# First attention in key and query blocks of 64: five score chunks a batch, square tiles on the diagonal, four own tokens

## The chip, the cores and the metric

One core of one Trainium2 chip. The metric is the device time of one launch in microseconds (us), the median of several runs. Engines: PE (TensorE matmuls, with PEld for its weight loads), DVE (VectorE), ACT (ScalarE), POOL (GpSimd), SP (SyncE, which issues the DMAs here).

## The reference, cut to what matters

```python
# x (4, 256, 128) is layer-normed to xn; 16 heads of 64; one key and value head for all; a null key and value in front
q = (xn @ Wq).reshape(b, n, 16, 64);  k, v = split(xn @ Wkv)
k, v = concat([nk, k]), concat([nv, v])
q = l2norm(q) * q_scale;  k = l2norm(k) * k_scale
sim = einsum('bhid,bjd->bhij', q, k) * 8 + concat([null_bias, rel_pos_bias(n)])
sim = where(triu(ones(n, n + 1), k=2), -max, sim)        # query i sees the null key and keys 0 to i
out = einsum('bhij,bjd->bhid', softmax(where(mask, sim, -max)), v)
y = layernorm(out @ Wout) * g_out
return x + ffn(y)      # ffn: a second attention (16 heads of 8), then 4 experts, the best 2 of each token
```

## The kernel before, in words

All of it is one function, `adaln_ffn`, written engine by engine: every engine has its own list of calls in a fixed order, and waits on semaphores for the others. The order of the work is therefore what the program says on each engine. Four batches of 256 tokens go through the first attention; batch 0 of the second attention begins while batch 3 of the first runs.

**Keys.** A batch has 257 keys: the null key and 256 tokens. EARLY is the null key and tokens 0 to 126, LATE is tokens 127 to 254, each 128 keys, one to a partition. Token 127 is missing from EARLY as the key of query 127, the last of the first query block, and token 255 from LATE as the key of query 255. These two "own" tokens go through a small path of their own, `extra_scores`, `extra_weights`, `weigh_extra`, whose results stand in `px`.

**Scores.** `scores(b, c)` (L1318, matmul L1334) makes six chunks a batch, c = 3g + k, of 128 keys x 1024 columns. For each half g of the head pairs, chunks k = 0, 1 are EARLY keys against all 256 queries of two head pairs, chunk k = 2 is LATE keys against queries 128 to 255 of four head pairs. The contraction is 64 long, so two heads (e = 0, 1) stand in the two row halves of the array, each with its own PSUM bank, 512 columns each. The scores lie in two buffers, so chunk n waits until the Exp of chunk n - 2 is done.

**Weights.** On ACT `weights(b, c)` (L634) turns a chunk into probabilities before normalisation with one Exp over 128 x 1024, whose bias and scale differ by partition (`key_shift`, `kin`: the key's mask and inverse norm). `extra_weights` (L641) does the same for the own tokens. On DVE `weigh(b, c)` (L967) multiplies the chunk by a table `eb` of exp(bias), which holds zeros above the causal diagonal; `weigh_extra` (L981) does it for the own tokens. `add_late(b)` (L976) adds the late chunk of the second half to the early ones, so that `sums(b, 1)` has fewer columns to read.

**Values and sums.** On PE `values(b, g)` (L1366) multiplies the chunks by the values: for each of two banks 512 early columns, 256 late ones and 4 of the own tokens, two 64-wide column tiles side by side. `sums(b, g)` (L1389, L1392) adds up the probabilities in four 32-wide column tiles. ACT copies the output out of PSUM (`evacuate`, L648). DVE makes the inverse sums (`inverse_sums`, L985 and L989, into `zin`), SP stores them to DRAM (L348) and reads them back spread over partitions (L353), and POOL multiplies the outputs by them in eight products, `normalised(b)` (L464). Then PE makes the output product, `out_product(b)` (L1399), and DVE and POOL the layer norm and the second attention's input (`stats_y` L994, `scaled_y` L1005, `x2_sums` L907 and L910, `x2_scaled` L914), which PE turns (`turn_x2`, L1419). `project2` (L1429), `round2` (L1484) and ACT's Exp L678 belong to the second attention; the experts' products (L1625) come last.

**Order on PE.** After a prologue, in which score chunks of batch 0 alternate with turning the queries (L1274 on PE, copied by ACT in L567), batch b runs as:

```python
scores(b, 2); scores(b, 3); sums(b - 1, 1); scores(b, 4); scores(b, 5)
values(b, 0); out_product(0) if b == 2; sums(b, 0); values(b, 1)
extra_scores(b + 1); scores(b + 1, 0); scores(b + 1, 1)
```

The bias tables come from DRAM ahead of that: SP stores a small table (L327) and reads it back as windows (L332) and single rows (L334, L338, L342).

Of the kernel before, what the change touches and what calls it, by code (L numbers as in the profile page):

```python
# [38 lines left out]
M = H // 2  # L39
HD = D // H  # L40
# [5 lines left out]
EARLY, LATE = slice(P + 1, KEYS), slice(1, P + 1)  # L46
GT = 3 * P
# [68 lines left out]
def adaln_ffn(nc, x_d, cols_d, rows_d, small_d, mask_d, null_d, wa_d, wb_d, out_d):  # L116
    with ExitStack() as ctx:
# [6 lines left out]
        def sem(name):  # L124
# [11 lines left out]
        mask_u8 = sb("mask_u8", [P, B, 3], U8)  # L136
        mask = sb("mask", [P, B, 3])
# [4 lines left out]
        sum_rows = sb("sum_rows", [P, 4, 32])  # L142
        later = sb("later", [P, P])
# [21 lines left out]
        eb0 = sb("eb0", [P, 2, M, S])  # L165
        eb1 = sb("eb1", [P, 2, M, P])
        ebx = sb("ebx", [2, 2, M, 2])

# [13 lines left out]
        kx = sb("kx", [P, B, 2, 2])  # L182
        keys_space = sb("keys_space", [P, 2 * B * S])
        key_shift = sb("key_shift", [P, B, 3])
# [4 lines left out]
        kvt = sb("kvt", [P, B, 3, 2 * DH])  # L189
# [4 lines left out]
        px = sb("px", [P, 2, 2, P])  # L194
        px_heads = px[:].rearrange("p b q (r x) -> p b x r q", x=32)
# [11 lines left out]
        late_sum = keys_space[:, B * S:B * S + 1024]  # L207
# [61 lines left out]
            bias_top table_ready table_stored windows_loaded_0 windows_loaded_1 windows_copied bias_loaded  # L269
            x_parts x_stat x_var x_rstd shift_x_ready xc_ready xt_done xb_ready xk_ready kv_proj kv_read ksq_ready kss_raw kss_ready kinv_ready  # L270
            kx_ready root_ln root_exp root_steps q_proj qsq_ready qss_raw qss_ready qinv_ready qn_ready q_turned qt_ready
            qk_chunk qk_x exp_done px_exp px_ready mult_done late_added pv_done z_done o_evac
# [43 lines left out]
        def _(sp):  # L316
# [12 lines left out]
            for g in range(2):  # L329
                for e in range(2):  # L330
                    src = bass.AP(tensor=table_d.tensor, offset=(8 * g + e) * TW + 1, ap=[[1, P], [2 * TW, 4], [1, S]])
                    sp.dma_start(eb0[:, e, 4 * g:4 * g + 4], src).then_inc(s[f"windows_loaded_{g}"], 16)  # L332
            src = bass.AP(tensor=table_d.tensor, offset=P, ap=[[TW, 1], [TW, 2], [2 * TW, M], [1, P]])
            sp.dma_start(eb1[P - 1:P], src).then_inc(s["bias_loaded"], 16)  # L334
            for e in range(2):
                for k in range(2):
                    src = bass.AP(tensor=table_d.tensor, offset=e * TW + P - 1, ap=[[2 * TW, 1], [2 * TW, M], [1, 1]])
                    sp.dma_start(ebx[k:k + 1, e, :, 1 - k:2 - k], src, allow_slow_non_contiguous=True).then_inc(s["bias_loaded"], 16)  # L338
            for g in range(2):
                sp.wait_ge(s[f"windows_loaded_{g}"], 32)  # L340
# [397 lines left out]
        def _(dve):  # L738
# [230 lines left out]
            def add_late(b):  # L969

                dve.wait_ge(s["mult_done"], 6 * b + 6)
                if b:
                    dve.wait_ge(s["z_done"], 2 * b)
# [783 lines left out]
```

## Time and profile before

| | |
|---|---|
| median of the runs before | 233.54 us (233.43 to 233.88, 3 runs) |
| profiled execution, its own time | 233.65 us |
| its span in the trace | 231.9 us |
| granted TensorE clock, mean over the span | 0.999 |
| PE busy | 211.6 us of the span, 91% |
| chain that ended last | PE 66%, DVE 16%, ACT 9%, issue 4%, DMA 2%, POOL 2% |

The span is the stretch of the trace from the first to the last instruction; 1.75 us of the run lie around it. The chain is followed back from the last instruction to what released each one, so its shares tell which engine the end waited for. Idle time of an engine off that chain costs nothing.

### The profile page before, as it was taken

The page shows a single profiled execution, that of the slowest core. Times are in us where ns is not written, and L with a number is a line of the kernel's source. Part 1 is how long each engine was busy: PE and PEld are TensorE (multiplying, and loading weights), DVE is VectorE, ACT ScalarE, POOL GpSimd, SP SyncE. Part 2 cuts the span into 40 slices and gives each one's busy share as a digit, 9 for nine tenths or more (in the row PEclk, how much of TensorE's full clock was granted, in tenths as well). Part 3 has the DMA queues.
Part 4 walks back from the last instruction along what each step waited for, and adds up shares of the span by engine and source line. Part 5 has one row for each costly group of instructions (what it writes and reads, how often), then busy time and mean ns, then how long its engine had stood idle before and what let it go on. Part 6 is the DMA issues. An engine that isn't in the chain of part 4 may idle for free.

```text
span 231.9 us, 4540 instructions
## 1 busy us (share of the span) xinstructions
PE 211.6 (91%) x1814; PEld 143.8 (62%) x1814; DVE 144.1 (62%) x310; ACT 118.3 (51%) x169; POOL 72.6 (31%) x137
## 2 busy tenths in 40 slices
PE   7879987979999999999998789978979999999995
PEld 6644354535345448445766557755666898999884
DVE  2889998628295597699780673553834464356424
ACT  2276777984672861465136447448465624224240
POOL 7564146503000680691182173200405040040000
PEclk9999999999999999999999999999999999999999
DMA  6920570000006107100704400000000000000000
GB/s 213 404 92 3 120 253 3 1 0 3 0 4 158 24 5 164 21 0 17 170 0 88 100 3 0 3 0 3 3 1 3 0 3 23 0 0 27 23 0 23
DMA packets 5920, 11.33 MB, mean 49 GB/s; under 512 B 792, under 2 KB 4988, under 8 KB 5132
## 3 DMA queue, kind: packets, MB, share of 16 engines
q1 hardware_dynamic: 5900, 11.06, 17.1%
q8 instruction: 14, 0.23, 0.4%
q14 instruction: 6, 0.05, 0.1%
HBM read 10.42 MB, written 0.63 MB: 48 GB/s over the span
## 4 chain that ended last, share of the span: by engine, by line
PE 66%; DVE 16%; ACT 9%; issue 4%; DMA 2%; POOL 2%; SPq 0%; ACTq 0%; DVEq 0%
PE banks L1625 14%; PE banks L1366 10%; PE banks L1334 7%; PE banks L1399 6%; PE banks L1484 5%; PE banks L1389 4%; ACT probs L634 4%; ACT probs L678 3%; PE banks L1663 3%; PE banks L1677 3%; PE banks L1488 2%; DVE qss L792 2%; PE banks L1274 2%; DMA rows<-in_rows 2%; PE banks L1429 2%
## 5 line engine op out<-in xcount | busy, mean ns | idle before, releaser
L967 DVE TENSOR_TENSOR probs<-probs,eb 128x1024 f32<-128x1024 f32 x24 | 31.1, 1336 | 3.1 <-ACT probs L634 3.0
L678 ACT ACTIVATE probs<-banks,shift 128x1024 f32<-128x1024 f32 x24 | 25.7, 1110 | 13.4 <-PE banks L1488 13.4
L634 ACT ACTIVATE probs<-banks,key_shift,kin 128x1024 f32<-128x1024 f32 x24 | 28.1, 1201 | 4.9 <-PE banks L1392 3.2
L1334 PE MATMUL banks<-qt,kT 64*128 64x512 f32 x96 | 25.9, 632 | 1.9 <-ACT probs L634 1.8
L1366 PE MATMUL banks<-probs,kvt 128*64 128x512 f32 (+1 forms) x128 | 23.3, 496 | 0.0
L464 POOL TENSOR_TENSOR o_raw<-o_raw,spread 128x256 f32<-128x256 f32 x16 | 14.2, 921 | 23.0 <-DMA spread<-softmax_inverse_sums 23.0
L1484 PE MATMUL banks<-qt 32*128 32x256 f32 (+1 forms) x256 | 13.9, 341 | 3.9 <-DVE qt L957 1.9
L1625 PE MATMUL banks<-keys_space,wb 128*128 128x256 f32 x72 | 17.3, 382 | 0.0
L1255 PE MATMUL banks<-wa,on 128*128 128x512 f32 x32 | 15.6, 605 | 1.7 <-DVE probs L800 1.2
L711 ACT ACTIVATE o_raw<-banks 128x512 f32<-128x512 f32 x12 | 7.2, 598 | 19.5 <-PE banks L1625 19.5
L1366 PEld LDWEIGHTS banks<-probs,kvt 128*64 128x64 f32 x128 | 7.8, 137 | 12.9 <-issue 12.2
L1625 PE MATMUL banks<-o_raw,wb 128*128 128x256 f32 x64 | 15.2, 381 | 0.0
L1334 PEld LDWEIGHTS banks<-qt,kT 64*128 64x128 f32 x96 | 7.6, 185 | 11.5 <-ACT probs L634 8.6
L1484 PEld LDWEIGHTS banks<-qt 32*128 32x128 f32 x256 | 9.9, 185 | 7.4 <-ACT probs L678 3.8
L1625 PEld LDWEIGHTS banks<-keys_space,wb 128*128 128x128 f32 x72 | 13.3, 190 | 1.8 <-issue 0.2
L464 POOL TENSOR_TENSOR on<-on,spread 128x256 f32<-128x256 f32 x16 | 14.4, 933 | 0.0
L711 ACT ACTIVATE on<-banks 128x512 f32<-128x512 f32 (+1 forms) x16 | 8.7, 542 | 10.5 <-PE banks L1625 10.5
L505 POOL TENSOR_TENSOR ga<-euler,ga 128x16 f32<-128x16 f32 x2 | 5.8, 2910 | 23.0 <-DVE ga L1105 23.0
L1625 PEld LDWEIGHTS banks<-o_raw,wb 128*128 128x128 f32 x64 | 12.0, 190 | 1.6
L392 POOL TENSOR_TENSOR ve_rms<-sum_sq,rms_eps 128x2 f32<-128x2 f32 (+1 forms) x6 | 1.2, 196 | 34.8 <-DVE sum_sq L910 34.8
L648 ACT COPY on<-banks 128x1024 f32<-128x1024 f32 x4 | 4.0, 1012 | 14.2 <-PE banks L1366 8.9
L648 ACT COPY o_raw<-banks 128x1024 f32<-128x1024 f32 x4 | 4.1, 1013 | 13.6 <-PE banks L1366 8.1
(229 smaller groups left out, 422.2 us busy)
## 6 DMA issues: line engine op xcount, KB each, us to landing
spread<-softmax_inverse_sums SPq DMA_DIRECT2D x8, 512.0 KB, 5.7
eb<-bias_table SPq DMA_DIRECT2D x4, 512.0 KB, 6.3
wb<-in_wb SPq DMA_DIRECT2D x1, 1842.0 KB, 9.6
wa<-in_wa SPq DMA_DIRECT2D x1, 1192.0 KB, 6.5
x<-in_x SPq DMA_DIRECT2D x1, 512.0 KB, 3.6
out<-x SPq DMA_DIRECT2D x4, 128.0 KB, 1.8
rows<-in_rows SPq DMA_DIRECT2D x1, 456.0 KB, 4.6
softmax_inverse_sums<-zin SPq DMA_DIRECT2D x16, 4.0 KB
```

The source lines that it names most:

```text
L464: last = pool.tensor_tensor(ob[b % 2][:, m], ob[b % 2][:, m], spread[:, m], ALU.mult)
L634: nc_.activation(pb[c], sc[:, 1024 * (c % 2):1024 * (c % 2 + 1)], ACT.Exp, bias=key_shift[:, b, k:k + 1], scale=kin[:, b, k:k + 1]).then_i ...
L678: nc_.activation(pb[2 * (0, 2, 1)[n] + i], pair_of(("s", b, n, i)), ACT.Exp, bias=shift2[:, 3:4]).then_inc(s["pair_act"], 1)
L711: nc_.activation(out, src if width < 512 else halves(src, 2), func, scale=scale).then_inc(s["u_act"], 1)
L967: v.tensor_tensor(p, p, w, ALU.mult).then_inc(s["mult_done"], 1)
L1255: last = mm(slot(t)[:, 512 * k:512 * (k + 1)], xb[:, b, P * i:P * (i + 1)], wa[:, A_Q + 512 * k:A_Q + 512 * (k + 1)], start=True, stop=True)
L1334: last = mm(out.rearrange("p (m i) -> p m i", m=rhs.shape[1]), lhs, rhs, start=True, stop=True)
L1366: last = mm(out, vn[:, b, part], rhs, start=(part == 0), stop=(part == 2))
L1389: last = mm(out, sum_rows[:, 2 * e + g], rhs, start=(g == 0 and e == 0 and part == 0), stop=False, skip_group_check=True)
L1399: last = mm(mb[:, S + D * t:S + D * (t + 1)], ob[b % 2][:, m, P * t:P * (t + 1)], wa[:, A_O + D * m:A_O + D * (m + 1)], start=(m == 0), st ...
L1484: mm(bank[r][:, wide * i:wide * (i + 1)], k[rows_, j, first:first + P], q[rows_, first:S], start=(i == 0), stop=False, skip_group_check=True)
L1625: last = mm(sc[:, 512 * (n % 4) + S * o:512 * (n % 4) + S * (o + 1)], wb[:, w + HID * i + P * o:w + HID * i + P * (o + 1)], part, start=(i ...
```

## The change

The blocks become 64 tokens wide. EARLY and LATE stay the same 128 keys each, but a main chunk now takes EARLY keys against queries 64 to 255 (192) and LATE keys against queries 192 to 255 (64) of two head pairs, 384 + 128 columns in each row half; there are four main chunks a batch (`MAIN = 0, 1, 3, 4`). What is left of the causal triangle, keys before token 63 against queries 0 to 63 and tokens 127 to 190 against queries 128 to 191, goes into chunk 2 for all heads, in 64x64 tiles with 64 keys on either half of the partitions. So five chunks a batch take the place of six, and tokens 63, 127, 191 and 255 are own tokens. `N` is 5, and chunk n of the whole run is kept in buffer n % 6.

Main chunks and the diagonal chunk have two sets of bias and scale, so each Exp becomes two instructions. The values of 64 keys and `kin` have to stand on the other half of the partitions too, which three DMAs and a POOL copy do. `add_late` is gone; the own tokens' probabilities are summed by two small reductions on DVE and enter the sums by one matmul of four columns. SP issues 28 small DMAs ahead of the first batch where it issued 10. The sums' row order and the heads' order are permuted to suit. The batch order on PE becomes scores 2, sums, scores 3, scores 4.

```diff
+ENDS = slice(0, P + F + 1, F)
+DIAGONALS = (P + F + 1, 0), (F + 1, P)
+MAIN = (0, 1, 3, 4)
+HEADS = [8 * e + 4 * i + c for c in range(4) for i in range(2) for e in range(2)]
...
+            for e in range(2):
+                for half in range(2):
+                    first, end = (8 * e + (e ^ half)) * TW, F * (half + 1)
+                    for j, n in ((0, F - 1), (1, F)):
+                        src = bass.AP(tensor=table_d.tensor, offset=first + F + 1, ap=[[1, n], [2 * TW, 4], [1, F]])
+                        sp.dma_start(eb_diag[end - F:end - F + n, e, j], src).then_inc(s["bias_loaded"], 16)
+                    src = bass.AP(tensor=table_d.tensor, offset=first + GT, ap=[[TW, 1], [2 * TW, 4], [1, F]])
+                    sp.dma_start(eb_diag[end - 1:end, e, 0], src).then_inc(s["bias_loaded"], 16)
+            src = bass.AP(tensor=table_d.tensor, offset=P - 1, ap=[[0, 4], [TW, H], [1, 1]])
+            sp.dma_start(eb_own[:, :, None], src, allow_slow_non_contiguous=True).then_inc(s["own_loaded"], 16)
+            for e in range(2):
+                for i in range(2):
+                    src = bass.AP(tensor=table_d.tensor, offset=(8 * e + 4 * i) * TW + P + F, ap=[[TW, 1], [TW, 4], [1, F]])
+                    sp.dma_start(eb[P - 1:P, :, e, 384 + F * i:384 + F * (i + 1)], src).then_inc(s["bias_loaded"], 16)
+            sp.wait_ge(s["windows_loaded"], 64)
+            for e in range(2):
+                for i in range(2):
+                    src = bass.AP(tensor=table_d.tensor, offset=(8 * e + 4 * i) * TW + GT, ap=[[TW, 1], [TW, 4], [1, S - F]])
+                    sp.dma_start(eb[P - 1:P, :, e, (S - F) * i:(S - F) * (i + 1)], src).then_inc(s["bias_loaded"], 16)
+            sp.wait_ge(s["ld_null"], 16)
+            sp.wait_ge(s["kv_read"], 2)
+            for part in range(2):
+                sp.dma_start(kvt[0:F, :, 3 + part, DH:], kvt[F:P, :, part, DH:]).then_inc(s["kv_copied"], 16)
+            sp.wait_ge(s["kinv_ready"], 1)
+            sp.dma_start(kin_diag[0:F], kin[F:P, :, 0:2]).then_inc(s["kin_copied"], 16)
...
-            def later_windows(g):
-                pool.wait_ge(s[f"windows_loaded_{g}"], 32)
-                pool.tensor_copy(eb1[0:P - 1, :, 4 * g:4 * g + 4], eb0[0:P - 1, :, 4 * g:4 * g + 4, 0:P]).then_inc(s["windows_copied"], 1)
+            def later_windows(half):
+                pool.wait_ge(s["windows_loaded"], 64)
+                early = eb[0:P - 1, 2 * half:2 * half + 2, :, 0:384].rearrange("p c e (m i) -> p (c e) m i", m=2)
+                late = eb[0:P - 1, 2 * half:2 * half + 2, :, 384:512].rearrange("p c e (m i) -> p (c e) m i", m=2)
+                pool.tensor_copy(late, early[:, :, :, 0:F]).then_inc(s["windows_copied"], 1)
...
-                    last = pool.tensor_tensor(ob[b % 2][:, m], ob[b % 2][:, m], spread[:, m], ALU.mult)
+                    last = pool.tensor_tensor(ob[b % 2][:, m], ob[b % 2][:, m], spread[:, 4 * (m % 2) + m // 2], ALU.mult)
...
-            def weights(b, c):
-                act.wait_ge(s["qk_chunk"], 6 * b + c + 1)
-                if b:
-                    act.wait_ge(s["z_done"], 2 * b - 1 + c // 3)
-                k = c % 3 // 2
-                nc_.activation(pb[c], sc[:, 1024 * (c % 2):1024 * (c % 2 + 1)], ACT.Exp,
-                               bias=key_shift[:, b, k:k + 1], scale=kin[:, b, k:k + 1]).then_inc(s["exp_done"], 1)
+            def weights(b, i):
+                n = N * b + i
+                act.wait_ge(s["qk_chunk"], n + 1)
+                if i and b:
+                    act.wait_ge(s["z_done"], 2 * b - 1 + i // 3)
+                elif b > 1:
+                    act.wait_ge(s["z_done"], 2 * b - 2)
+                told = halves(sc[:, 1024 * (n % 2):1024 * (n % 2 + 1)], 2)
+                kept = halves(pb[n % 6], 2)
+                if i == 2:
+                    if b == 0:
+                        act.wait_ge(s["kin_copied"], 16)
+                        act.wait_ge(s["kin_halves"], 1)
+                    parts = [(kept[:, :, w], told[:, :, w], key_shift[:, b, 3 + j:4 + j], kin_diag[:, b, j:j + 1])
+                             for j, w in enumerate((slice(0, S), slice(S, 2 * S)))]
+                else:
+                    parts = [(kept[:, :, w], told[:, :, w], key_shift[:, b, j:j + 1], kin[:, b, j:j + 1])
+                             for j, w in enumerate((slice(0, 384), slice(384, 512)))]
+                for dst, part, shift, scale in parts:
+                    last = nc_.activation(dst, part, ACT.Exp, bias=shift, scale=scale)
+                last.then_inc(s["exp_done"], 1)
...
-                part = px_heads[0:2, b % 2, 0:4]
-                v.tensor_tensor(part, part, ebx[:].rearrange("k e (g r) q -> k (e g) r q", g=2), ALU.mult).then_inc(s["px_ready"], 1)
+                v.tensor_tensor(px[:, b % 2], px[:, b % 2], ebx[:].rearrange("x e m q -> x (e m q)"), ALU.mult).then_inc(s["px_ready"], 1)
+                dve.wait_ge(s["px_ready"], b + 1)
+                for e in range(2):
+                    sums = px_sums[:, b % 2, F * e:F * (e + 1)].rearrange("p (i c) -> p c i", i=2)[:, 0:4]
+                    last = v.tensor_reduce(sums, px_heads[:, b % 2, e], AX.X, ALU.add)
+                last.then_inc(s["px_summed"], 1)
...
+                bank = [sc[:, 1024 * (n % 2) + 512 * j:1024 * (n % 2) + 512 * (j + 1)] for j in range(2)]
+                half = [slice(DH * e, DH * (e + 1)) for e in range(2)]
+                if i == 2:
+                    for j, (key, query) in enumerate(DIAGONALS):
+                        for e in range(2):
+                            by_bank = qt[half[e], b].rearrange("p (g k i) s -> p g k i s", g=2, k=2)
+                            for h in range(2):
+                                out = bank[e][half[h], S * j:S * (j + 1)].rearrange("p (i g q) -> p g i q", i=2, g=2)
+                                last = mm(out, kT[half[e], b, key:key + F], by_bank[:, :, e ^ h, :, query:query + F], start=True, stop=True, skip_group_check=True)
+                else:
+                    m = 2 * MAIN.index(i)
+                    for keys_, query, at in ((EARLY, F, 0), (LATE, S - F, 384)):
+                        for e in range(2):
+                            out = bank[e][:, at:at + 2 * (S - query)].rearrange("p (m i) -> p m i", m=2)
+                            last = mm(out, kT[half[e], b, keys_], qt[half[e], b, m:m + 2, query:S], start=(at == 0), stop=(at > 0), skip_group_check=True)
                 last.then_inc(s["qk_chunk"], 1)
...
+                diag = pb[(N * b + 2) % 6].rearrange("p (e j i g q) -> p e j g i q", e=2, j=2, i=2, g=2)
+                half = slice(0, F), slice(F, P)
+                values_of = (vn[half[0], b, 3], vn[half[1], b, 0]), (vn[half[0], b, 4], vn[half[1], b, 1])
+                for part in range(5):
+                    for k in range(2):
+                        c = 2 * g + k
+                        main = pb[(N * b + MAIN[c]) % 6]
...
+                            elif part < 4:
+                                j, h = part - 2, e ^ k
+                                out, keys_, rhs = by_pair[:, :, P * j:P * j + F], values_of[j][h], diag[half[h], e, j, g]
                             else:
-                                out, rhs = by_pair[:, :, P - 1:S:P], px_heads[:, b % 2, 2 * e + g, 2 * k:2 * k + 2]
-                            last = mm(out, vn[:, b, part], rhs, start=(part == 0), stop=(part == 2))
+                                out, keys_, rhs = by_pair[:, :, F - 1:S:F], vn[0:4, b, 2], px_heads[:, b % 2, e, c]
+                            last = mm(out, keys_, rhs, start=(part == 0), stop=(part == 4), skip_group_check=True)
...
+                for k in range(2):
+                    c = 2 * g + k
+                    main = pb[(N * b + MAIN[c]) % 6]
+                    for first, at, width in ((F, 0, S - F), (S - F, 384, F)):
+                        for t in range(4):
+                            e, i = divmod(t, 2)
+                            part = 512 * e + at + width * i
+                            mm(zb[32 * t:32 * (t + 1), first:S], sum_rows[:, c], main[:, part:part + width],
+                               start=(g == 0 and k == 0 and at == 0), stop=False, skip_group_check=True)
+                diag = pb[(N * b + 2) % 6].rearrange("p (e j i g q) -> p e i g j q", e=2, j=2, i=2, g=2)
+                for t in range(4):
+                    e, i = divmod(t, 2)
+                    ones = sum_halves[:, 32 * (2 * e + g):32 * (2 * e + g + 1)]
+                    last = mm(halves(zb[32 * t:32 * (t + 1), 0:S], 2)[:, :, 0:F], ones, diag[:, e, i, g], start=False, stop=False, skip_group_check=True)
                 if g == 1:
-                    for q in range(2):
-                        last = mm(zb[:, P * (q + 1) - 1:P * (q + 1)], px[:, b % 2, q], sum_rows[:, 0, 0:1], start=False, stop=True, skip_group_check=True)
+                    pe.wait_ge(s["px_summed"], b + 1)
+                    last = mm(zb[:, F - 1:S:F], px_sums[:, b % 2], own_query[:], start=False, stop=True, skip_group_check=True)
                 last.then_inc(s["z_done"], 1)
...
             for b in range(B - 1):
                 if b:
                     scores(b, 2)
+                    sums(b - 1, 1)
                     scores(b, 3)
-                if b:
-                    sums(b - 1, 1)
                 scores(b, 4)
-                scores(b, 5)
                 values(b, 0)
...
             scores(3, 2)
-            scores(3, 3)
             project2(0)
             sums(2, 1)
+            scores(3, 3)
             scores(3, 4)
-            scores(3, 5)
```

The change moves instructions at two places that matter later. First PE in batch 1, from the end of `values(0, 1)`. Names: `qt` queries, `kT` keys, `probs` the chunks, `keys_space` the late addition, `kvt` values, `sum_rows` and `sum_halves` columns of ones. Before:

```order
L1345 MATMUL banks<-qt,kx 2x16 x2
L1334 MATMUL banks<-qt,kT 128x512 x8
L1389 MATMUL banks<-probs,sum_rows 32x128 x4
L1389 MATMUL banks<-keys_space,sum_rows 32x128 x4
...
L1392 MATMUL banks<-sum_rows,px 128x1 x2
L1334 MATMUL banks<-qt,kT 128x512 x4
L1366 MATMUL banks<-probs,kvt 64x512 x2
L1366 MATMUL banks<-probs,kvt 64x2x128 x2
L1366 MATMUL banks<-px,kvt 64x4 x2
```

The same place now:

```order
L1395 MATMUL banks<-qt,kx 4x32 x2
L1384 MATMUL banks<-qt,kT 128x384 x2
L1384 MATMUL banks<-qt,kT 128x128 x2
...
L1378 MATMUL banks<-qt,kT 64x2x2x64 x8
L1440 MATMUL banks<-probs,sum_rows 32x192 x4
L1440 MATMUL banks<-probs,sum_rows 32x64 x4
...
L1446 MATMUL banks<-probs,sum_halves 32x2x64 x4
L1449 MATMUL banks<-own_query,px_sums 128x4
L1384 MATMUL banks<-qt,kT 128x384 x2
...
L1424 MATMUL banks<-probs,kvt 64x2x192 x4
L1424 MATMUL banks<-probs,kvt 64x2x64 x12
L1424 MATMUL banks<-px,kvt 64x8 x4
```

Three chunks instead of four stand ahead of the sums, the third in square tiles, and two again behind them; of the twelve 64-column matmuls in a `values` the last eight are square tiles.

Second DVE, from the own tokens of batch 1 to the late addition. Names: `px` own tokens, `zmx` and `zin` the sums and their inverse. Before:

```order
L981 TENSOR_TENSOR px<-px,ebx 2x4x4x2
L967 TENSOR_TENSOR probs<-probs,eb 128x1024 x3
L985 TENSOR_SCALAR zmx<-banks 128x256
L989 RECIPROCAL zin<-zmx 128x256
L967 TENSOR_TENSOR probs<-probs,eb 128x1024 x3
L976 TENSOR_TENSOR keys_space<-probs 128x1024
```

The same place now:

```order
L1027 TENSOR_TENSOR px<-px,ebx 4x64
L1031 TENSOR_REDUCE px_sums<-px 4x4x2 x2
L1023 TENSOR_TENSOR probs<-probs,eb 128x1024 x2
L1023 TENSOR_TENSOR probs<-probs,eb_diag 128x1024
L1036 TENSOR_SCALAR zmx<-banks 128x256
L1040 RECIPROCAL zin<-zmx 128x256
L1023 TENSOR_TENSOR probs<-probs,eb 128x1024 x2
```

Two reductions come ahead of the first product, and one product and the late addition go from behind the inverse sums.

## Rows read from the trace of the kernel before

**Rows 1.** The page: busy time of each engine, and the chain by engine.

```profile
PE 211.6 (91%) x1814; PEld 143.8 (62%) x1814; DVE 144.1 (62%) x310; ACT 118.3 (51%) x169; POOL 72.6 (31%) x137
...
PE 66%; DVE 16%; ACT 9%; issue 4%; DMA 2%; POOL 2%; SPq 0%; ACTq 0%; DVEq 0%
```

**Rows 2.** Windows, batch 1: PE, PEld, DVE, ACT, POOL busy, clock, DMA share, GB/s.

```profile
60.00:76.00 16.00, 15.26 (x146) 7.11 (x146) 10.53 (x10) 9.20 (x10) 0.00 (x0) 1.00 0.28 67
```

**Rows 3.** Chain of waits, batch 1: start, length, what it was.

```profile
60.66 0.39 ACT px L641
...
62.28 2.22 PE banks L1334 x8
64.50 1.01 PE banks L1389 x32
65.51 0.55 PE banks L1392 x4
...
68.53 2.91 PE banks L1366 x22
71.45 1.44 PE banks L1389 x32
...
76.75 0.40 ACT px L641
```

**Rows 4.** Timeline of PE, batch 1: start, length, instructions, idle time before.

```profile
59.84 1.99 PE L1334 MATMUL banks<-qt,kT 64*128 64x512 f32 x8
...
65.98 1.13 PE L1334 MATMUL banks<-qt,kT 64*128 64x512 f32 x4
```

**Rows 5.** Groups of ACT's Exp (busy, mean ns), and two of them in the timeline.

```profile
L634 ACT ACTIVATE probs<-banks,key_shift,kin 128x1024 f32<-128x1024 f32 x24 | 28.1, 1201 | 4.9 <-PE banks L1392 3.2 <-PE banks L1334 0.7
L641 ACT ACTIVATE px<-banks,key_shift,kin 2x32 f32<-2x32 f32 x4 | 1.6, 396 | 0.4 <-PE banks L1345 0.4
...
51.63 2.30 ACT L634 ACTIVATE probs<-banks,key_shift,kin 128x1024 f32<-128x1024 f32 x2 [0.67 <-PE banks L1334]
```

**Rows 6.** Timelines of DVE and POOL around the normalisation of batch 0, and batch 2's.

```profile
66.55 1.75 DVE L989 RECIPROCAL zin<-zmx 128x256 f32<-128x256 f32 x1
68.22 3.42 DVE L967 TENSOR_TENSOR probs<-probs,eb 128x1024 f32<-128x1024 f32 x3
...
77.55 8.47 POOL L464 TENSOR_TENSOR o_raw<-o_raw,spread 128x256 f32<-128x256 f32 x8 [22.96 <-DMA spread<-softmax_inverse_sums]
78.34 5.03 DVE L967 TENSOR_TENSOR probs<-probs,eb 128x1024 f32<-128x1024 f32 x3 [0.96 <-ACT probs L634]
...
117.72 5.71 POOL L464 TENSOR_TENSOR o_raw<-o_raw,spread 128x256 f32<-128x256 f32 x8
```

**Rows 7.** Timelines of ACT, DVE and PE ahead of batch 0's values.

```profile
46.93 1.01 ACT L567 COPY qt<-banks 128x1024 f32<-128x1024 f32 x1
...
49.19 1.01 ACT L567 COPY qt<-banks 128x1024 f32<-128x1024 f32 x1
...
51.00 0.20 DVE L981 TENSOR_TENSOR px<-px,ebx 2x32 f32<-2x32 f32 x1 [5.05 <-ACT px L641]
...
52.38 1.51 PE L1366 MATMUL banks<-probs,kvt 128*64 128x512 f32 x8
```

**Rows 8.** Chain (two output products), DVE between them, and PE's start on round 2.

```profile
87.53 3.77 PE banks L1399 x32
...
108.87 3.77 PE banks L1399 x32
...
94.95 0.42 DVE L910 TENSOR_REDUCE sum_sq<-scratch 128x2 f32<-128x256 f32 x1
96.45 0.94 DVE L914 TENSOR_TENSOR xc<-x,rs_rms 128x256 f32<-128x256 f32 x1 [1.08 <-POOL rs_rms L394]
...
119.33 1.15 PE L1484 MATMUL banks<-qt 32*128 32x256 f32 x16
```

**Rows 9.** Timeline of SP's queue: the issue of the own tokens' and the last tables.

```profile
27.59 2.55 SPq L338 DMA_DIRECT2D ebx<-bias_table  x4
...
34.20 0.60 SPq L342 DMA_DIRECT2D eb<-bias_table  x1
```

More of the change, by code:

```diff
@@ L39 @@
 M = H // 2
+F = S // 4
+N = M // 2 + 1
 HD = D // H
@@ L328, in _ @@
             sp.wait_ge(s["table_stored"], 16)
[L329 to L334, printed above, removed]
@@ L335, in _ @@
-            for e in range(2):
[L336 to L340, printed above, removed]
-            src = bass.AP(tensor=table_d.tensor, offset=GT, ap=[[TW, 1], [TW, 2], [2 * TW, M], [1, S]])
@@ L433, in _ @@
             pool.wait_ge(s["consts"], 1)
-            for buf in (table[:], kvt[:, :, 2], px[:], ebx[:]):
+            for buf in (table[:], kvt[:, :, 2], px_sums[:]):
                 pool.memset(buf, 0.0)
             pool.memset(zeros[:], 0.0).then_inc(s["cleared"], 1)
+            step(pool.memset(sum_halves[:], 0.0))
+            for half, first in ((0, (0, 65)), (1, (1, 64))):
+                pool.memset(sum_halves[F * half:F * (half + 1), first[0]:first[0] + 35:34], 1.0)
+                step(pool.memset(sum_halves[F * half:F * (half + 1), first[1]:first[1] + 35:34], 1.0))
             rstd(mv_x[:, 0:4, 1], ln_eps, ve_x[:, 0:4], rs_x[:, 0:4], s["x_stat"], s["x_rstd"], s["x_var"], 0)
@@ L1351, in values @@
                 pe.wait_ge(s["px_ready"], b + 1)
+                if b == 0:
+                    pe.wait_ge(s["kv_copied"], 32)
                 if b or g:
                     pe.wait_ge(s["o_evac"], 2 * b + g)
-                late = pb[3 * g + 2].rearrange("p (e m i) -> p e m i", e=2, m=4)
-                for k in range(2):
-                    for part in range(3):
+                diag = pb[(N * b + 2) % 6].rearrange("p (e j i g q) -> p e j g i q", e=2, j=2, i=2, g=2)
+                half = slice(0, F), slice(F, P)
@@ L1745 @@
     mask[:, :, 1] = told[:, S - 2:P - 2:-1].T
-    mask[:2, :, 2] = told[:, S - 1::-P].T
-    arrays = {"x": a["x"].reshape(B * S, D), "cols": cols, "rows": rows, "small": np.stack([c["b2"], c["null_attn_bias"]], axis=1),
+    mask[:4, :, 2] = told[:, S - 1::-F].T
+    for half in range(2):
+        mask[F * half:F * half + F - 1, :, 3] = told[:, F - 2::-1].T
+        mask[F * half + F - 1, :, 3] = True
+        mask[F * half:F * (half + 1), :, 4] = told[:, P + F - 2:P - 2:-1].T
+    arrays = {"x": a["x"].reshape(B * S, D), "cols": cols, "rows": rows, "small": np.stack([c["b2"], c["null_attn_bias"]], axis=1)[heads],
               "mask": mask, "null": np.concatenate([cond[0], cond[1]])[None], "wa": wa, "wb": wb}
```

150 lines of the change are left out of this document (65 added, 85 removed).

## The prediction

> **What bounds the kernel now.** I read the page first, for the engine at the end. PE is busy 211.6 us of the span and has 66% of the chain that ended last [rows 1]. Then the windows by stage: in batch 1 PE works 15.26 of 16.00 us, at a granted clock of 1.00 [rows 2]. So the first attention is PE's work, with short waits. The chain of waits says which: one batch takes 76.75 - 60.66 = 16.09 us, nearly all of it score chunks, sums and values [rows 3]; what is left are waits for ACT's Exp, 16.00 - 15.26 = 0.74 us. A change that takes columns from PE should thus pay.
>
> The timelines of POOL and DVE show a second bound close behind. The inverse sums of batch 0 are ready at 66.55 + 1.75 = 68.30. They go through DRAM, and POOL starts on its eight products at 77.55, 9.25 later, and ends at 86.02 [rows 6]. PE begins the output product that needs them at 87.53 [rows 8]. PE can come 1.5 us sooner there and no more. This is why I don't multiply a gain by four batches.
>
> **PE's columns.** Two chunks take 1.99 and one 1.13 [rows 4]. The difference, 0.86 us for 512 columns (row halves side by side count once), is 1.68 ns a column. Values stream 2 x (512 + 256 + 4) = 1544 columns, 2.60 at that price; the chain shows 2.91 [rows 3], so 0.31 is fixed. Sums of 768 columns take 1.44 and of 512 take 1.01 [rows 3]: the same 1.68 ns, and 0.15 fixed, which I take as the price of changing the tile shape, too.
> - Scores: one chunk of six goes, -0.86. The diagonal chunk is 8 matmuls of 256 columns; if its four square tiles run side by side, that is 512 columns, a chunk like the others.
> - Values: 1024 columns of main chunks, 8 square matmuls of 128 that make 256 if four run abreast, 16 of own tokens: 1296, so 2.18 + 0.31, and two more changes of shape at 0.15: 2.79. That is -0.12 each, -0.24 a batch.
> - Sums: 640 columns each, 1.08 + 0.15 = 1.23, twice 2.46 for 1.44 + 1.01: nothing. The own tokens' matmuls, 0.55 for two [rows 3], are now one: -0.27.
>
> In all -1.37 us of PE's work a batch. With less waiting for ACT (three chunks ahead of the sums instead of four) I get a batch of 14.0 us for 16.09.
>
> The squares are priced nowhere in the trace before. The bounds are four abreast (above) and two abreast: 256 columns more in each values, +0.43, and 512 more in the diagonal chunk, +0.86. I take four, since every shape in the rows, two row halves in the scores and four column tiles in the sums, runs abreast at one price.
>
> **ACT.** One Exp over 1024 columns takes 1.20, over 32 columns 0.40 [rows 5]: 0.81 ns a column and 0.37 fixed. So 768 take 0.99 and 256 take 0.58. Two Exps back to back take 2.30 and not 2.40 [rows 5], an overlap of 0.10, so a pair takes 1.47. Its bounds are 1.20 (the second start all hidden) and 1.57 (no overlap). A batch needs 5 x 1.37 = 6.85 of ACT for 6 x 1.10 = 6.6, about even, but each single chunk comes 0.27 later.
>
> **DVE.** One product (3.42 / 3 = 1.14 [rows 6]) and the late addition of the same size go, together some 2.3 a batch, beside PE for the most part. Two reductions come: between 0.20, a product as small [rows 7], and 0.42, a reduction of 256 columns [rows 8], each. Theirs is 32, so I take 0.20, with the wait between 0.45 for both. They stand before the batch's next product and hold it up.
>
> **SP and POOL ahead of batch 0.** Four single-row issues take 2.55, 0.64 each [rows 9]. After the windows come 21 table DMAs, from some 27 to 40.3 where the last was issued at 34.20; then three copies, to 42.3, and some 2 us to land: near 44. The scale for the diagonal chunk is needed by its Exp, one Exp ahead of the copy at 46.93 [rows 7], so at 45.7. DVE stands still for 5.05 us after its first two products [rows 7], which covers late tables. Both cost nothing; if the queue were over 1.7 us later than that, every us would count in full. POOL's window copies halve, which pays for its small additions.
>
> **Batch 0.** ACT alternates a copy and an Exp, 49.19 - 46.93 = 2.26 a step [rows 7]. With 1.01 + 1.47 - 0.10 = 2.38 a step, four steps are 0.5 late. The reductions add 0.45 before the product that values(0, 0) waits for. So that starts at 53.3 for 52.38 [rows 7]. Behind it PE saves 0.21 and twice 0.12: batch 1 starts 0.5 late.
>
> **The normalisation of batch 0.** In batch 1 the inverse sums stand on DVE behind the product of the diagonal chunk. Counted from PE's first chunk at 59.84 [rows 4], the own tokens' Exp ends at 60.66 + 0.39 - 59.84 = 1.21 [rows 3], three pairs at 1.21 + 1.47 + 2 x 1.37 = 5.42, the product at 6.56, the inverse 2.24 later (68.30 - 66.06, from the end of the sums [rows 3, 6]): 8.80, for 8.46 before. With the later start of 0.5 that is 69.1. Add 9.25: POOL starts at 78.3. Its eight products took 8.47 with three DVE products in the same time, which slowed to 5.03 for 3.42, and 5.71 with few beside them [rows 6]: 2.76 / 3 = 0.92 of POOL's time for each DVE product beside it. Batch 2 now runs 2 us sooner, so three to four DVE products fall there: 8.5 to 9.4, ready at 86.8 to 87.7. PE came there 87.53 - 59.84 - 16.09 = 11.6 after its batch's first chunk; with a chunk, the own tokens, a values and the waits shorter that is 10 or a little less, from 74.3 on: 84.2. It now waits about 3 us. The output product starts near 87.2 for 87.53: **of 2 us that PE saves by there, 0.3 is left.**
>
> **From there to round 2.** Between the first and the second output product, 87.53 and 108.87 [rows 8], PE saves its 1.37 of one batch. Of that 0.45 goes to the reductions, which on DVE stand behind the layer norm's last product (96.45 [rows 8]) and before the first product of batch 3, and 0.25 to the longer Exps; some 0.2 is covered by the layer norm's chain. That leaves 0.5. The second output product thus starts 0.8 sooner, at 108.1. From its end on a chain of DVE and POOL (layer norm, second input) leads to PE's round 2 at 119.33 [rows 8]; nothing in it is touched, so it moves by 0.8 as a whole, and so does all that follows.
>
> The sum: 233.65 for the profiled execution, less 0.8, is 232.85. That execution is 0.11 above the median of 233.54, so I forecast **232.8 us**.
>
> **Rivals.**
>
> *B, POOL and DVE don't collide.* Should the four products fall ahead of POOL's start or behind its end, normalising takes 5.71 and a little, and the data are ready at 84 to 86.1; PE starts the output product some 1.4 sooner than before, and the same 0.5 follows: 231.6 to 231.8. For it: the batch is shorter, so DVE has longer gaps. Against it: PE's earlier arrival moves the products in the same direction as POOL's start, and five of them stand in a batch of 14 us. 0.2.
>
> *C, square tiles run only two abreast; slower.* The two row halves of a values part write the same PSUM bank, in opposite partition halves; in the scores of before, each row half has its own bank. If such writers take turns, values(0, 0) and (0, 1) each take 0.43 more and the diagonal chunk of batch 1 takes 0.86 more, all ahead of the inverse sums: 1.7, and the output product starts at 88.9 for 87.53. In batch 3 as much again, 0.43 + 0.86 + 0.43, of which the layer norm's chain hides half or more. -0.8 + 1.7 + (0 to 0.8) gives 234.4 to 235.2. It decides from two serial squares on: at +0.25 a values and +0.4 a chunk the gain is gone. For it: no row shows row tiles that share a bank. Against it: the diagonal chunk keeps a bank for each row half, so only the values part of it may hold. 0.2. The Trainium skill, TensorEngine Tiling (Array Packing), section Gotcha 1: PSUM Pressure, says that different row tiles can't access the same PSUM bank at the same time; by that rule this case holds for the values, and the forecast's 2.79 would be 3.2 there. No run so far shows it.
>
> *D, the change does little: pairs of Exp without overlap.* At 1.57 a pair, batch 0 is 0.9 late and the third Exp of batch 1 another 0.3; the normalised output is ready near 87.7, and batch 3 loses 0.4 of its 0.5. 233.4 to 233.6. 0.1.
>
> *E, the clock.* It was granted at 1.00 in batch 1, where PE waits 0.74 us in all [rows 2]. A wait of 3 us before the output product is new. Should the clock fall to its lower level, the product's 3.77 would take up to twice that: 236 and more. 0.05. The remaining 0.03 is for the tables' queue.
>
> **How the numbers follow.** Forecast (A): 0.42, with a range of its own of 232.2 to 233.4 (pairs at 1.20 to 1.57, reductions at 0.4 to 0.84). The whole range runs from 231.4 (B, with short pairs) to 234.7, into C; outside are half of C, E and a little of B. A measurement of this kernel tells 0.2%, 0.47 us, from no change. Faster by more: three quarters of A and all of B, 0.52. Same: the rest of A and D, 0.20. Slower: C, E and the queue, 0.28.
>
> **What would show it.** Right: values near 2.8 us and a diagonal chunk of 0.86 to 1.1; pairs of Exp near 1.47; batch 1 near 14 us; POOL's first product near 78; PE idle for about 3 us in front of the first output product, released by POOL. Wrong: values at 3.2 (C); no idle time there (B); a clock under 1.00 after it (E); an Exp of the diagonal chunk of batch 0 that waits for a DMA. If the output product starts after 88, the forecast is wrong in its sign.

## The result and the profile after

The median was **236.21 us** (235.34 to 236.99, four runs) beside 233.60 for the kernel before: ratio 1.0109, interval 1.0089 to 1.0128. The change is slower by 1.1%, where a gain of 0.8 us was forecast. The four runs stand in two pairs, 235.34 and 235.51 at a mean granted clock of 0.991 and 0.993, 236.92 and 236.99 at 0.983. The profiled one is the 235.34.

The page of the changed kernel, busy times and the chain by engine:

```profile
PE 206.6 (88%) x2094; PEld 152.1 (65%) x2094; DVE 135.9 (58%) x310; ACT 117.8 (50%) x185; POOL 73.6 (31%) x146
...
PE 56%; DVE 18%; ACT 9%; POOL 6%; DMA 5%; issue 4%; SPq 1%; ACTq 0%; DVEq 0%; POOLq 0%
```

PE is busy 5.0 us less than in [rows 1], and DVE 8.2 less. Yet POOL and DMA now have 11% of the chain for 4%. The chain of waits shows what entered it (start, length):

```profile
67.55 1.76 DVE zin L1040
...
72.14 6.67 DMA spread<-softmax_inverse_sums
...
78.88 9.47 POOL o_raw L506 x8
...
88.49 5.44 PE banks L1456 x32
...
110.69 3.77 PE banks L1456 x32
...
121.05 1.12 PE banks L1539 x16
```

This is the normalisation of batch 0, which ended 1.5 us ahead of PE in [rows 6, 8]. Now PE waits for it, and the first output product takes 5.44 us while the second, the same work, takes 3.77. The timeline of PE gives the wait, in brackets, and two more places:

```profile
53.41 2.54 PE L1424 MATMUL banks<-probs,kvt 128*64 128x384 f32 x32 [1.10 <-DVE probs L1023]
...
60.61 2.01 PE L1384 MATMUL banks<-qt,kT 64*128 64x384 f32 x16
...
74.99 2.00 PE L1384 MATMUL banks<-qt,kT 64*128 64x384 f32 x16
...
88.49 5.44 PE L1456 MATMUL banks<-wa,o_raw 128*128 128x128 f32 x32 [3.19 <-POOL o_raw L506]
```

Windows over that stretch (the eighth column is the granted clock) tell why the product is slow:

```profile
86.00:88.00 2.00, 0.00 (x0) 0.00 (x0) 1.76 (x2) 0.00 (x0) 2.00 (x2) 1.00 0.01 3
88.00:90.00 2.00, 1.51 (x12) 1.54 (x13) 0.00 (x0) 0.00 (x0) 0.34 (x1) 0.91 0.33 61
90.00:92.00 2.00, 2.00 (x11) 2.00 (x11) 0.00 (x0) 0.00 (x0) 0.00 (x0) 0.50 0.96 242
92.00:94.00 2.00, 2.00 (x17) 1.88 (x19) 0.03 (x1) 0.00 (x0) 0.00 (x0) 0.73 1.01 217
```

PE does nothing from 86 to 88; after it has started again the clock is at its lower level (0.50 is 1.2 of 2.4 GHz) for a while. A batch, 74.99 - 60.61 = 14.38, is 1.7 shorter than before, where the forecast had 2.1. DVE's products beside POOL's:

```profile
77.66 3.04 DVE L1023 TENSOR_TENSOR probs<-probs,eb 128x1024 f32<-128x1024 f32 x2 [1.01 <-ACT probs L690]
80.62 1.75 DVE L1023 TENSOR_TENSOR probs<-probs,eb_diag 128x1024 f32<-128x1024 f32 x1
...
84.40 3.36 DVE L1023 TENSOR_TENSOR probs<-probs,eb 128x1024 f32<-128x1024 f32 x2
```

There are five. The first took 1.23 us and ended as POOL began; the other four stand within POOL's 9.47 us. In [rows 6] three stood in its 8.47; a fourth began at 85.41, 0.6 us before its end.

The working theory, W: the output product starts late because the normalised data are late, and PE's wait there brings the clock down behind it. Rivals: P, the lower clock comes of something else in the changed kernel; S, the loss lies in smaller chunks, pairs of Exp and square tiles.

### The profile page after: what moved, and what is told of

It reads as the page before. It is cut to its first block, busy times and chain, and to the rows that moved or that the text cites. A ratio compares the mean times of both kernels' runs of the same rounds, so it can differ in the third digit from the quotient of the medians.

```text
span 233.6 us, 5143 instructions
## 1 busy us (share of the span) xinstructions
PE 206.6 (88%) x2094; PEld 152.1 (65%) x2094; DVE 135.9 (58%) x310; ACT 117.8 (50%) x185; POOL 73.6 (31%) x146
## 4 chain that ended last, share of the span: by engine, by line
PE 56%; DVE 18%; ACT 9%; POOL 6%; DMA 5%; issue 4%; SPq 1%; ACTq 0%; DVEq 0%; POOLq 0%
PE banks L1679 14%; PE banks L1456 7%; PE banks L1424 6%; PE banks L1539 5%; POOL o_raw L506 4%; ACT probs L690 3%; ACT probs L733 3%; PE banks L1717 3%; PE banks L1731 3%; DMA spread<-softmax_inverse_sums 3%; PE banks L1543 2%; DVE qss L847 2%; PE banks L1384 2%; PE banks L1440 2%; PE banks L1486 2%
## 5 line engine op out<-in xcount | busy, mean ns | idle before, releaser
L690 ACT ACTIVATE probs<-banks,key_shift,kin 128x768 f32<-128x768 f32 (+1 forms) x32 | 22.6, 775 | 4.6 <-PE banks L1384 4.2
L1023 DVE TENSOR_TENSOR probs<-probs,eb 128x1024 f32<-128x1024 f32 x16 | 21.0, 1325 | 3.8 <-ACT probs L690 3.6
L506 POOL TENSOR_TENSOR o_raw<-o_raw,spread 128x256 f32<-128x256 f32 x16 | 15.2, 979 | 24.4 <-DMA spread<-softmax_inverse_sums 24.4
L1424 PE MATMUL banks<-probs,kvt 64*64 64x128 f32 (+2 forms) x256 | 20.4, 333 | 1.3 <-DVE probs L1023 1.3
L1424 PEld LDWEIGHTS banks<-probs,kvt 128*64 128x64 f32 (+1 forms) x256 | 11.8, 134 | 9.5 <-issue 6.1
L1384 PE MATMUL banks<-qt,kT 64*128 64x384 f32 (+1 forms) x128 | 16.6, 393 | 0.0
L1384 PEld LDWEIGHTS banks<-qt,kT 64*128 64x128 f32 x128 | 10.5, 186 | 5.1 <-issue 0.3
L1456 PE MATMUL banks<-wa,o_raw 128*128 128x128 f32 x64 | 9.2, 313 | 3.2 <-POOL o_raw L506 3.2
```

The lines of the kernel that those rows point to most:

```text
L506: last = pool.tensor_tensor(ob[b % 2][:, m], ob[b % 2][:, m], spread[:, 4 * (m % 2) + m // 2], ALU.mult)
L690: last = nc_.activation(dst, part, ACT.Exp, bias=shift, scale=scale)
L1023: v.tensor_tensor(pb[n % 6], pb[n % 6], w, ALU.mult).then_inc(s["mult_done"], 1)
L1384: last = mm(out, kT[half[e], b, keys_], qt[half[e], b, m:m + 2, query:S], start=(at == 0), stop=(at > 0), skip_group_check=True)
L1424: last = mm(out, keys_, rhs, start=(part == 0), stop=(part == 4), skip_group_check=True)
L1456: last = mm(mb[:, S + D * t:S + D * (t + 1)], ob[b % 2][:, m, P * t:P * (t + 1)], wa[:, A_O + D * m:A_O + D * (m + 1)], start=(m == 0), st ...
```

## The experiments

All but e3 start from the changed kernel. Times are medians, with the span of the runs.

**e1_fill.** Other work into the wait.

```diff
                 if b == 2:
+                    sums(b, 0)
+                    scores(b + 1, 0)
+                    scores(b + 1, 1)
                     pe.wait_ge(s["px_exp"], b + 1)
                     out_product(0)
...
```

The same three calls are gone from their old place behind it.

> The changed kernel with sums(2, 0), scores(3, 0) and scores(3, 1) moved ahead of out_product(0), 3.2 us of work into PE's wait of 3.19 us. Theory W (the output product starts late because the normalised data are late, and PE's long wait brings the clock down right behind it): the product still starts near 88.5, but takes 3.8 instead of 5.4 at a clock of 1.00, and what follows has 3.2 us less in front of it: 232.7 to 233.7 us. Rival P (the lower clock comes from what the changed kernel does elsewhere, not from the wait): the product still takes 5.4, and only up to 1 us is gained: 234.4 to 235.3. Rival S (the loss is in the smaller chunks, pairs of Exp and square tiles ahead of there): no gain beyond 0.5.

236.26 us (234.25 to 236.92): no gain, as S said, so W's expected time was missed. Its timeline of PE:

```profile
89.98 3.81 PE L1456 MATMUL banks<-wa,o_raw 128*128 128x128 f32 x32
95.04 2.54 PE L1424 MATMUL banks<-probs,kvt 128*64 128x384 f32 x32 [1.25 <-ACT o_raw L704]
...
99.94 0.44 PE L1476 MATMUL banks<-ident,xc 128*128 128x128 f32 x2 [1.71 <-DVE xc L970]
100.64 1.68 PE L1378 MATMUL banks<-qt,kT 64*64 64x256 f32 x16 [0.26 <-ACT probs L690]
```

The output product has its 3.8 us back, as W said. But the waits turned up behind it, 1.25 and 1.71 us, and the clock fell there: the diagonal chunk takes 1.68 for 1.09 (granted clock 0.63 from 100 to 104). And the product came at 89.98 instead of 88.49, for a reason that e2 shows better.

**e2_dummy.** No work moved, the wait filled with matmuls that nothing reads.

```diff
+                    for _ in range(7):
+                        mm(mb[:, S:2 * S], ident[:], wa[:, 0:S], start=True, stop=True)
                     out_product(0)
```

> The changed kernel with seven matmuls of 256 columns ahead of out_product(0), whose results nothing reads (3.0 us by the rows; the output product overwrites them). No other work is moved. W: the product starts at 88.5 as before and takes 3.8, clock 1.00; time less by 1.67, 233.7 us, and the runs near 236.9 are gone. P and S: 5.4 for the product, 235.3 to 237 us.

235.34 us (234.81 to 235.38). Timeline of PE:

```profile
53.73 4.03 PE L1424 MATMUL banks<-probs,kvt 128*64 128x384 f32 x32 [1.10 <-DVE probs L1023]
...
86.94 3.29 PE L1515 MATMUL banks<-wa,ident 128*128 128x256 f32 x14
90.12 3.84 PE L1456 MATMUL banks<-wa,o_raw 128*128 128x128 f32 x32
```

The window behind it:

```profile
92.00:94.00 2.00, 2.00 (x22) 1.88 (x24) 0.00 (x1) 0.00 (x0) 0.00 (x0) 1.00 1.05 254
```

The product is at 3.84, so W holds at its place and P doesn't. The transfers that ran beside the slow product (a DMA share of 0.96 and 1.01, the column behind the clock, in the windows of the result) run beside this one too, at 1.05 and a clock of 1.00, so they aren't what slowed it. But the expected 1.67 us weren't gained, as values(0, 0) took 4.03 for 2.54. There is a second place where the clock falls, behind the wait of 1.10 us in front of values(0, 0), in some executions: here in three of four runs, by their clock of 0.993. That would make the two pairs of runs in the result; e6's profile shows a run of the slower kind. The fourth run, 234.81 at a clock of 1.000, is 1.0 above what e5 reaches, and no profile tells why.

**e3_before_late.** The kernel before, with the wait alone.

```diff
                 for m in range(M):
+                    if b == 0 and m == M - 1:
+                        pool.wait_ge(s["table_stored"], 16)
+                        for _ in range(7):
+                            step(pool.memset(table[:], 0.0))
```

> The kernel before, with seven clearings of a dead table on POOL ahead of the last product of normalised(0), some 4.7 us, so that out_product(0) starts near 90.6 and PE waits some 3 us there, without any of the change. W: the product takes 5.4 instead of 3.8 and the clock falls below 1.00 behind the wait; 233.6 + 3.1 + 1.6, less up to 1 that the chain gives back: 237.3 to 238.3 us. P: the clock stays at 1.00, the product 3.8: 235.7 to 236.7.

239.31 us (238.84 to 239.76), ratio 1.0243. PE's timeline, and the window behind the wait:

```profile
91.27 5.23 PE L1403 MATMUL banks<-wa,o_raw 128*128 128x128 f32 x32 [3.74 <-POOL o_raw L468]
...
92.00:94.00 2.00, 2.00 (x12) 2.00 (x11) 0.00 (x0) 0.00 (x0) 0.00 (x0) 0.50 0.93 233
```

The same lower clock behind a wait in a kernel that has nothing of the change: P falls. The time is above W's range, as the wait was 3.74 and not 3.1, and none of it was given back: 3.74 and 1.46 of the product are the 5.2 that the profiled run, 238.86, lost.

**e4_inv_first.** The normalisation sooner.

```diff
             for b in range(2):
-                weigh(b, 2)
                 if b:
                     inverse_sums(b - 1)
+                weigh(b, 2)
```

> The changed kernel with inverse_sums(0) ahead of the diagonal chunk's product of batch 1 on DVE. W: inverse sums of batch 0 ready near 68.2 for 69.3, POOL starts near 77.8, output product near 87.4; PE is held up by 1.5 in batch 1 (the product comes 2.2 later), so it waits under 1.5 us ahead of the output product; the clock stays and the product takes 3.8: 232.5 to 233.3 us. S (the normalisation isn't what counts): PE's 1.5 us is lost: 236 to 237.

**232.39 us** (232.31 to 232.61), ratio 0.9942, interval 0.9922 to 0.9962. DVE, POOL and PE:

```profile
66.57 1.75 DVE L1040 RECIPROCAL zin<-zmx 128x256 f32<-128x256 f32 x1
...
69.45 2.54 PE L1424 MATMUL banks<-probs,kvt 128*64 128x384 f32 x32 [1.45 <-DVE probs L1023]
...
78.54 8.49 POOL L506 TENSOR_TENSOR o_raw<-o_raw,spread 128x256 f32<-128x256 f32 x8 [23.94 <-DMA spread<-softmax_inverse_sums]
...
87.24 3.84 PE L1456 MATMUL banks<-wa,o_raw 128*128 128x128 f32 x32
```

The inverse sums are ready 1.0 us sooner, PE gives up 1.45 us in batch 1 (and 0.53 in batch 2), fewer DVE products fall beside POOL's (8.49 us for 9.47), and PE arrives with the data: no wait. One line moved on DVE turns the change from a loss into a gain, just better than W's 232.5 to 233.3. S, which said 236 to 237, is refuted as the main cause.

**e5_dummy2.** e2, and two such matmuls ahead of values(0, 0).

```diff
+                if b == 0:
+                    for _ in range(2):
+                        mm(oa[:, 0:S], ident[:], wa[:, 0:S], start=True, stop=True)
                 values(b, 0)
```

> The kernel of e2_dummy with two more unread matmuls of 256 columns ahead of values(0, 0), into its PSUM bank, where PE waits 1.10 us for the diagonal chunk's product (e2's profiled run had the lower clock there, 4.03 us for a values of 2.54). W, taken further (waits of PE at either of the two places bring the clock down, and the changed kernel has no other loss than these and the late normalisation): no execution shows a lower clock at the two places, all runs lie within 0.4 us, at 233.4 to 234.0. P (the clock falls by itself in some executions): runs at 235 and more remain.

233.80 us (233.60 to 234.33, ten runs), ratio 1.0005, interval 0.9996 to 1.0015; every clock 0.997 or above. None lies at 235 or more, as P would have it, though two are above W's 234.0. This is the changed kernel at full clock: level with the kernel before. So of its 2.6 us, the clock is nearly all, and what remains is a gain of 0.8 that didn't come.

**e6_late_sums.** The reductions behind the product.

```diff
                 weigh(b, 2)
+                extra_sums(b)
...
```

`extra_sums` holds the two reductions, taken out of `weigh_extra`; batches 2 and 3 call it at the same place.

> The changed kernel with the two reductions of the own tokens moved behind the diagonal chunk's product on DVE, in every batch. If the reductions hold up batch 0 as the rows say (0.44 from the own tokens' product to the diagonal chunk's product): values(0, 0) starts 0.25 to 0.45 sooner, and so does the normalisation; PE still waits some 3 us ahead of the output product, so the clock still falls: 234.7 to 235.2 us in the runs where it falls at that place alone. If they were hidden: no change.

236.57 us (235.26 to 237.05). The wait ahead of values(0, 0) is 0.80 for 1.10, so the reductions cost 0.3 there; in the time that drowns. The one run with a single fall by its clock (0.991) took 235.26, not the 234.7 to 235.2 expected. The profiled run, 237.05 at a clock of 0.983, has both falls:

```profile
53.43 4.18 PE L1429 MATMUL banks<-probs,kvt 128*64 128x384 f32 x32 [0.80 <-DVE probs L1023]
...
90.22 5.44 PE L1461 MATMUL banks<-wa,o_raw 128*128 128x128 f32 x32 [3.21 <-POOL o_raw L506]
```

**e7_late_inv.** e4 and e6 together.

> Both moves: the inverse sums of batch 0 ahead of the diagonal chunk's product of batch 1, and the reductions behind the diagonal chunk's products. W: no long wait ahead of the output product, no fall of the clock, and 0.3 to 0.5 less than the first move alone: 231.9 to 232.2 us. If POOL's products, not PE, set the output product there: 232.3 to 232.5.

232.19 us (232.15 to 232.30), ratio 0.9931, interval 0.9917 to 0.9945; the output product starts at 86.78 with no wait: W's range.

**e8_one_exp.** The price of the pairs.

```diff
-                for dst, part, shift, scale in parts:
-                    last = nc_.activation(dst, part, ACT.Exp, bias=shift, scale=scale)
+                shift, scale = parts[0][2:]
+                nc_.activation(pb[n % 6], sc[:, 1024 * (n % 2):1024 * (n % 2 + 1)], ACT.Exp, bias=shift, scale=scale)
```

> The changed kernel with one Exp over 1024 columns for each chunk instead of two; left out is the second set of scale and bias (the late keys are scaled as the early ones). By the forecast's price of a pair, 1.47 for 1.20: batch 1 starts 0.5 sooner, inverse sums of batch 0 near 68.3, output product near 87.6. PE's wait there stays near 3 us (PE comes sooner, too), so the clock still falls: 234.3 to 234.9 us. If the pairs of Exp were the main loss (S): 233.5 or less.

235.93 us (234.50 to 236.92), above the expected 234.3 to 234.9. The runs with one fall of the clock (0.991 and 0.992) are at 234.50, 234.51 and 235.35; the first two lie 0.84 under the changed kernel's 235.34, the third doesn't, so what the pairs cost in the total stays open between 0 and 0.8. They aren't the loss: PE's wait stays 3.20, the fall at values(0, 0) stays in most runs by their clock, and the best run is 0.9 above the kernel before.

**e9_half.** DVE's share in POOL's time.

```diff
-                v.tensor_tensor(pb[n % 6], pb[n % 6], w, ALU.mult)
+                c = 512 if b == 2 else 1024
+                v.tensor_tensor(pb[n % 6][:, 0:c], pb[n % 6][:, 0:c], w[:, 0:c], ALU.mult)
```

> The changed kernel with DVE's products of batch 2 on 512 of their 1024 columns; left out is the bias on the other half of batch 2's probabilities. If DVE's products beside POOL's make the normalisation long (0.92 us of POOL for each whole one, 4 of them in the changed kernel's 9.47): POOL's eight products take 7.2 to 8.0, the output product starts near 87, and PE waits 1.2 to 1.8 ahead of it instead of 3.19. If POOL is slow for another reason: 9.4 again and a wait of 3 or more. The time hangs on the clock: 232.8 to 233.6 us where it stays, 1.5 more for each place where it falls.

231.67 us (231.23 to 231.87), ratio 0.9908, every clock 0.997 or above. POOL and PE:

```profile
79.01 7.32 POOL L506 TENSOR_TENSOR o_raw<-o_raw,spread 128x256 f32<-128x256 f32 x8 [24.35 <-DMA spread<-softmax_inverse_sums]
...
86.47 3.81 PE L1457 MATMUL banks<-wa,o_raw 128*128 128x128 f32 x32 [1.22 <-POOL o_raw L506]
```

POOL starts at the same time and needs 2.15 us less; it, the product's start and the wait are where expected. DVE's products are what makes it long: 2.15 for two whole ones less is 1.1 a product, and 9.47 - 5.71 for four is 0.9, for the forecast's 0.92. The time came out 1.1 below the expected range. Beside e4, which keeps its clock too, it agrees: the product starts 0.77 sooner and the time is 0.72 less.

**e10_guard** is e7 with the two unread matmuls of e5 ahead of values(0, 0); **e11_late_inv** is e7 again, on the same chip.

> The kernel of e7_late_inv with two unread matmuls of 256 columns ahead of values(0, 0), as in e5_dummy2, into a wait of 0.80 us that they fill or overfill by 0.1 to 0.3 us. If the fall of the clock at that place (seen in e2, e6 and e8, not in e4 and e7) is a risk of e7, too, this kernel is free of it: all runs 232.1 to 232.5 us. If e7 is free of it anyway, the two kernels differ by the 0.1 to 0.3 us that overfill.

> The kernel of e7_late_inv once more, beside e10_guard: 232.1 to 232.3 us if the clock stays in every execution; runs at 233.5 and more, at a clock under 0.995, if it falls at values(0, 0) in some.

e10: **232.17 us** (231.75 to 232.64, six runs), ratio 0.9935, interval 0.9922 to 0.9949, no clock under 0.998; three of the six lie outside the expected 232.1 to 232.5. e11: 232.21 in the median of twelve, but three of its runs are at 233.74 to 234.26 with clocks of 0.990 to 0.993, and one more took 343.49 at a clock of 0.559, which nothing here explains. By the clock of the three, the fall at values(0, 0) is a risk of e7 too; the profiled run, 232.00, has none. That the guard takes it away in e10 isn't shown by six runs, where e7 and e11 have 3 such runs in 17; e5's ten runs without a fall, beside three of four in e2, speak for it. It has no cost that shows. e10 is 0.65% faster than the kernel before, as e7 is (0.69%), and faster than the changed kernel by more.

## Why the prediction was wrong

**Right.** The price of PE's columns: the values take 2.85 us (chain, 40 matmuls) for 2.79, the diagonal chunk 1.09, like a main chunk. The pairs of Exp, 1.44 to 1.47 for 1.47. The reductions, 0.44 from the own tokens' product to the diagonal chunk's, for 0.45. Values(0, 0) at 53.41 for 53.3.

**Right by luck.** PE's wait ahead of the output product, 3.19 for "about 3": the data came 1.3 late and PE came 1.1 late, at 85.3 for 84.2.

**C was wrong.** Square tiles run four abreast though their row halves write one bank. The group of the square matmuls in the windows of batch 1 (60 to 76 us, two and a quarter values):

```profile
L1424 PE MATMUL banks<-probs,kvt 64*64 64x128 f32 x36 | 1.6, 280 | 0.0
```

Each values has 16 records there, 0.7 us. Four start within 0.02 us, and the next four 0.11 us later, which is the step at which two 64-wide tiles of as many columns start just before them. Taking turns would have made the values 3.2 and not 2.85. The rule of the Trainium skill, TensorEngine Tiling (Array Packing), Gotcha 1: PSUM Pressure, that row tiles can't access a bank at the same time, isn't borne out by this trace in the sense of a lost time: here they wrote opposite partition halves of it.

**The step that failed: the wait was priced as time lost once.** The forecast put 3 us of waiting ahead of the output product, and took the product behind it at 3.77. It took 5.44. The forecast put the clock's part at nothing, though its rows held no wait of that length. This was case E, with the right place and mechanism and a chance of 0.05. E's price was too high for the profiled run ("up to twice" is 7.5; it was 1.4 times), but a second fall, which no case named, adds 1.5 in half of the runs. That one comes behind a wait that the forecast could have read off its own numbers: values(0, 0) start 0.9 later than before, one score chunk of 0.86 fewer stands ahead of them, and that part was put 0.5 late, which leaves about 1.3 us without work (measured: 1.10). With both waits filled (e5) the time is 233.80, 1.0 above the forecast.

**A term mis-sized: the output product's start**, forecast at 87.2, measured at 88.49. Of the 1.3 us, 0.2 is the inverse sums (69.3 for 69.1; batch 1 began at 60.6 for 60.3, as PE was 0.2 late at 39.3 already: x landed at 4.98 us for 4.46), 0.3 the way through DRAM (9.58 for 9.25), 0.5 POOL's eight products (9.47 for a middle of 8.95), 0.1 the step from POOL to PE, the rest rounding. The forecast's own bound for four products beside POOL's was 9.4; it took the middle, and four stood there.

**A second one: the batch**, 14.38 for 14.0. The forecast let PE's waits for ACT, 0.74 a batch, go nearly whole. One of 0.68 stayed, ahead of the diagonal chunk, while PE's work fell by more than the 1.37 of the sum:

```profile
63.30 1.09 PE L1378 MATMUL banks<-qt,kT 64*64 64x256 f32 x16 [0.68 <-ACT probs L690]
```

This brought PE later to the wait and hid behind it.

**From there** the sum gave back 0.5, the trace 0.9: from the end of the output product to PE's round 2, 121.05 - 93.93 = 27.1 for 119.33 - 91.30 = 28.0 before.

Together: +1.3 and +1.67 at the output product, -0.4 behind it, are 2.6 above the forecast of 232.85 for such a run; measured 2.5.

**Open:** why values(0, 0) finds a lower clock in some executions and not in others of the same kernel, and why none of e4's four, e9's four and e7's first five showed it though PE's program is the same up to there (a wait of 1.10 and 0.80) and e6 did. In e4, the wait of 1.45 ahead of another values didn't lower the clock either. The profiles hold a hint that no run tested. All start with the same twenty warm-up matmuls, of which one starts every 0.43 us until the clock rises and every 0.22 after, so that all twenty take longer the later it rises. Those of the result and of e2:

```profile
1.18 6.12 PE L1310 MATMUL banks<-warm 128*128 128x256 f32 x20 [1.18 <-POOL warm L397]
...
1.18 6.74 PE L1310 MATMUL banks<-warm 128*128 128x256 f32 x20 [1.18 <-POOL warm L397]
```

In the four profiles with a fall at values(0, 0) (e1, e2, e6, e8) they take 6.49 to 6.74 us, and in the five without one and without the guard 6.07 to 6.37 or 7.56 and 7.62. So it may hang on when the clock rose in that execution, and not on the kernel alone. The kernel before, in e3, took 6.70 there and kept its clock through its own values(0, 0).

x lands at 4.93 to 5.12 us in all eleven profiles of the changed kernel and its variants, and at 4.39 and 4.46 in the two of the kernel before; what makes it later wasn't tried.

## What to carry to other kernels

Work taken off the engine that bounds pays only up to the next thing it waits for; find that thing first (here a trip through DRAM and POOL that had 1.5 us to spare), and move its start in the same edit. A wait of some 3 us that a change opens in front of TensorE was paid twice here, once as idle time and once as the slower work behind it; filling it with matmuls that nothing reads is a cheap way to tell the two apart, and at times a cure. Moving real work into the wait only helps if no wait opens where the work came from.

## What the runs showed of the hardware

TensorE's granted clock fell to 0.50 behind waits of 3.2 and 3.7 us in all four profiles that have one (the result, e3, e6, e8), in both kernels; behind waits of 0.8 to 1.7 us sometimes (e1, e2, e6, e8), sometimes not (the result, e4, e7). An output product or a values behind such a fall took 1.4 to 1.7 us more (5.23 and 5.44 for 3.77, 3.96 to 4.18 for 2.54).

Four 64x64 tiles ran side by side at the price of one (values of 2.85 us, where turns would have made them 3.2), with two of them writing opposite partition halves of one bank. One DVE product of 128x1024 beside POOL's products cost POOL 0.9 to 1.1 us, and took up to 1.75 itself for 1.14 alone; halving DVE's products gave POOL 2.15 us back.
